# A message-passing network in eight passes: in three of them one operand of VectorE's sums is kept in PSUM instead of SBUF, and two buffers of the gated pass become single

## The edit

In `gate_out` the tiles `v_out` and `v_in` are no longer copied into SBUF; they stay in a PSUM bank `pv`, and the sixteen instructions of lines 1578 and 1585 read them there. To free that bank, `px` is halved to 512 columns: TensorE does products and transposes in two halves, and ScalarE copies each half in the same slot.

In `gated`, `new` moves from two SBUF tiles to one tile in PSUM (two banks). Lines 1697, 1699 and 1703 have one operand there; line 1701 writes its product into it. `agg` goes from two buffers to one to make room. So the zeroing of the next sums waits for the eviction of the group just before, and tanh waits until VectorE's four sums of the group before are done.

In `gcn_last`, the bias is copied once into a PSUM bank `pb`, and line 1862 reads it there.

```diff
@@ class Gates
-        self.v = {k: sb(f"v_{k}", [P, 2 * D], F32) for k in ("in", "out")}
@@ late_dve
-        for k in ("out", "in"):
-            link(dve.tensor_copy(self.v[k][:, :], pc[k]))
@@ gate_out
-        pG, px = ps("pG", [P, J, 2 * D], F32), ps("px", [P, GN], F32)
-        pc = {k: pG[:, 2 * i, :] for i, k in enumerate(("out", "in", "own"))}
+        pG, px = ps("pG", [P, J, 2 * D], F32), ps("px", [P, GH], F32)
+        pv = ps("pv", [P, 2, 2 * D], F32)
+        pc = {"out": pv[:, 0, :], "in": pv[:, 1, :], "own": pG[:, 0, :]}
@@ gate_out, tensor
-                        for j in range(J):
-                            c = slice(j * P, (j + 1) * P)
-                            pe.matmul(pG[:, j, :], fT[par][:, c], w.M["own"][:, :], start=True, stop=False)
-                            last = pe.matmul(pG[:, j, :], aT[par][:, c], w.M["out"][:, :], start=False, stop=True)
-                        last.then_inc(s_pG, 1)
-                        pe.wait_ge(s_nT, g + 1)
-                        pe.wait_ge(s_nx, g + 1)
-                        transposes(pe, px, nT[par], m.ident, range(J)).then_inc(s_px, 1)
+                        for k in range(H):
+                            for j in HALVES[k]:
...
+                            if k == H - 1:
+                                last.then_inc(s_pG, 1)
+                            else:
+                                pe.wait_ge(s_nT, g + 1)
+                            pe.wait_ge(s_nx, g * H + k + 1)
+                            transposes(pe, px, nT[par], m.ident, HALVES[k]).then_inc(s_px, 1)
@@ gate_out, vector
-                            last = dve.scalar_tensor_tensor(out=v[:, j, :], in0=w.v["out"][:, :],
+                            last = dve.scalar_tensor_tensor(out=v[:, j, :], in0=pv[:, 0, :],
...
-                            last = dve.scalar_tensor_tensor(out=v[:, j, :], in0=w.v["in"][:, :],
+                            last = dve.scalar_tensor_tensor(out=v[:, j, :], in0=pv[:, 1, :],
@@ gate_out, scalar
-                    if b:
-                        act.wait_ge(s_px, b[0] + 1)
-                        t.wait_free(act, "b", *b)
-                        act.copy(nx[b[1]][:, :], px[:, :]).then_inc(s_nx, 1)
+                        t.wait_free(act, "b", *a)
+                        for k in range(H):
+                            act.wait_ge(s_px, g * H + k + 1)
+                            act.copy(nx[par][:, k * GH:(k + 1) * GH], px[:, :]).then_inc(s_nx, 1)
@@ gated
-        agg = [sc.ps(f"agg{q}", [P, GN], F32) for q in range(2)]
-        pG = sc.ps("pG", [P, J, 2 * D], F32)
+        agg = [sc.ps("agg", [P, GN], F32)] * 2
+        pG, new = sc.ps("pG", [P, J, 2 * D], F32), sc.ps("new", [P, GN], F32)
@@ gated, tensor
-                    pe.wait_ge(s_ev, g + 1)
+                    pe.wait_ge(s_ev, g + 2)
@@ gated, vector
-                        linked(dve.tensor_tensor(d[par][:, :], nx[par][:, :], new[par][:, :], ALU.subtract))
+                        linked(dve.tensor_tensor(d[par][:, :], nx[par][:, :], new[:, :], ALU.subtract))
...
-                        linked(dve.tensor_tensor(xo[par][:, :], xt[par][:, :], new[par][:, :], ALU.add))
+                        linked(dve.tensor_tensor(xo[par][:, :], xt[par][:, :], new[:, :], ALU.add))
...
-                        linked(dve.tensor_tensor(d[par][:, :], d[par][:, :], gate[par][:, :], ALU.mult))
+                        linked(dve.tensor_tensor(new[:, :], d[par][:, :], gate[par][:, :], ALU.mult))
...
-                        linked(dve.tensor_tensor(xo[par][:, :], xo[par][:, :], d[par][:, :], ALU.add))
+                        linked(dve.tensor_tensor(xo[par][:, :], xo[par][:, :], new[:, :], ALU.add))
@@ gated, scalar
-                        act.activation(v3(new[par]), pG[:, :, D:2 * D], ACT.Tanh).then_inc(s_gate, 1)
+                        if not (isinstance(g, int) and g < 1):
+                            act.wait_ge(s_x, g * OWN)
+                        act.activation(v3(new), pG[:, :, D:2 * D], ACT.Tanh).then_inc(s_gate, 1)
@@ gcn_last
-        pn = ps("pn", [P, J, D], F32)
+        pn, pb = ps("pn", [P, J, D], F32), ps("pb", [P, D], F32)
@@ gcn_last, vector
-                        dve.tensor_tensor(v3(xt[par]), v3(xt[par]), b[:, None, :].to_broadcast([P, J, D]),
+                        dve.tensor_tensor(v3(xt[par]), v3(xt[par]), pb[:, None, :].to_broadcast([P, J, D]),
...
+                dve.tensor_copy(pb[:, :], b[:, :]).then_inc(s_pb, 1)
                 e.first(dve, rc)
+                dve.wait_ge(s_pb, 1)
```

More of the change, by code:

```diff
@@ L1063, in late_pe @@
         pe.matmul(pc["own"], self.ones[0:1, :], w.bg[:, :], start=False, stop=True).then_inc(self.s_p2, 1)
-        pe.wait_ge(self.s_d2, 11)
+        pe.wait_ge(self.s_d2, 9)
 def dense_in(nc, m, w, gates, x):
@@ L1525, in gate_out @@
                     stores_a=[(u, node_rows(m.U))], ready_a=lambda wait, g: wait(s_u, g + 2),
-                    stores_b=[(nx, node_rows(m.N))], ready_b=lambda wait, g: wait(s_nx, g + 2))
+                    stores_b=[(nx, node_rows(m.N))], ready_b=lambda wait, g: wait(s_nx, g * H + H + 1))
         with nc.Block() as block:
@@ L1555, in slot @@
                         pe.wait_ge(s_u, g + 1)
-                        for j in range(J):
-                            c = slice(j * P, (j + 1) * P)
-                            pe.matmul(pG[:, j, :], fT[par][:, c], w.M["own"][:, :], start=True, stop=False)
-                            last = pe.matmul(pG[:, j, :], aT[par][:, c], w.M["out"][:, :], start=False, stop=True)
-                        last.then_inc(s_pG, 1)
-                        pe.wait_ge(s_nT, g + 1)
-                        pe.wait_ge(s_nx, g + 1)
-                        transposes(pe, px, nT[par], m.ident, range(J)).then_inc(s_px, 1)
+                        for k in range(H):
+                            for j in HALVES[k]:
+                                c = slice(j * P, (j + 1) * P)
+                                pe.matmul(pG[:, j, :], fT[par][:, c], w.M["own"][:, :], start=True, stop=False)
+                                last = pe.matmul(pG[:, j, :], aT[par][:, c], w.M["out"][:, :], start=False, stop=True)
+                            if k == H - 1:
[4 more added lines that the diff above has]
+                            transposes(pe, px, nT[par], m.ident, HALVES[k]).then_inc(s_px, 1)
                 slots(pe, ahead, slot)
@@ L1612, in slot @@
                         if not (isinstance(g, int) and g < 2):
-                            act.wait_ge(s_px, g - 1)
+                            act.wait_ge(s_px, g * H - H)
                         act.activation(nT[par][:, :], fT[par][:, :], ACT.Identity, bias=w.cols["t"][:, :],
                                        scale=w.cols["s"][:, :]).then_inc(s_nT, 1)
-                    if b:
-                        act.wait_ge(s_px, b[0] + 1)
-                        t.wait_free(act, "b", *b)
-                        act.copy(nx[b[1]][:, :], px[:, :]).then_inc(s_nx, 1)
+                        t.wait_free(act, "b", *a)
+                        for k in range(H):
+                            act.wait_ge(s_px, g * H + k + 1)
+                            act.copy(nx[par][:, k * GH:(k + 1) * GH], px[:, :]).then_inc(s_nx, 1)
                 act.wait_ge(w.s_d2, 4)
@@ L1628, in gated @@
         sb, sem = sc.sb, sc.sem
-        agg = [sc.ps(f"agg{q}", [P, GN], F32) for q in range(2)]
-        pG = sc.ps("pG", [P, J, 2 * D], F32)
+        agg = [sc.ps("agg", [P, GN], F32)] * 2
+        pG, new = sc.ps("pG", [P, J, 2 * D], F32), sc.ps("new", [P, GN], F32)
         e = Edges(sc, m, "fwd", m.B, W_NODE, W_PLAIN, agg)
         norm = Norm(sc, m, scaled=True)
-        nx, xt, xo, aT, h, d, gate, new = ([sb(f"{n}{q}", [P, GN], F32) for q in range(2)]
-                                           for n in ("nx", "xt", "xo", "aT", "h", "d", "gate", "new"))
+        nx, xt, xo, aT, h, d, gate = ([sb(f"{n}{q}", [P, GN], F32) for q in range(2)]
+                                      for n in ("nx", "xt", "xo", "aT", "h", "d", "gate"))
         u = [sb(f"u{q}", [P, J * 2 * D], F32) for q in range(2)]
@@ L1831, in gcn_last @@
         agg = [ps(f"agg{p}", [P, GN], F32) for p in range(2)]
-        pn = ps("pn", [P, J, D], F32)
+        pn, pb = ps("pn", [P, J, D], F32), ps("pb", [P, D], F32)
         e = Edges(sc, m, "fwd", source, W_NODE, None, agg)
         own, aggS, xt, xo = ([sb(f"{n}{p}", [P, GN], F32) for p in range(2)] for n in ("own", "aggS", "xt", "xo"))
-        s_ev, s_pn, s_x, s_xb, s_order = (sem(n) for n in ("ev", "pn", "x", "xb", "order"))
+        s_ev, s_pn, s_x, s_xb, s_pb, s_order = (sem(n) for n in ("ev", "pn", "x", "xb", "pb", "order"))
         t = Traffic(sc, e, own=[(own, node_rows(source))],
```

## What the kernel has to compute

```python
x = x + gcn(h)                 # one layer, symmetric degree norm
x = x + rgcn(rgcn(h))          # two layers, four edge types
x = x + gated(h)               # batch norm, in and out sums, gates
x = x + gcn(gcn(gcn(h)))       # three layers
```

```python
a = concat(sum_in(f @ W_in * w_in), sum_out(f @ W_out * w_out))
fi, fn = split(a @ Wg_in + bg_in);  bz, bh = split(f @ Wg_out)
gate, new = sigmoid(fi + bz), tanh(fn + bh)
out = new + gate * (f - new)
```

## Baseline

| | us |
|---|---|
| median of 3 executions (lowest, highest) | 6596.49 (6595.43, 6599.3) |
| the profiled execution, whole | 6618.69 |
| its span from first to last instruction | 6617.0 |
| TensorE busy, share of the span | 5301.4, 80% |
| VectorE busy | 4190.1, 63% |
| ScalarE busy | 2898.3, 44% |
| GpSimd busy | 4697.2, 71% |
| mean granted TensorE clock | 0.893 |

### Its profile

The page is one execution under the profiler, slowest core; times in us unless marked ns, Lnnn a source line. Parts: engine busy times, 40 slices in busy tenths (PEclk is TensorE's granted clock), DMA queues, the critical chain, the costliest instruction groups (busy, mean ns, idle before and its releaser), DMA issues. The chain is left out here.

```text
span 6617.0 us, 108425 instructions
## 1 busy us (share of the span) xinstructions
PE 5301.4 (80%) x25729; PEld 3606.2 (54%) x25729; DVE 4190.1 (63%) x15189; ACT 2898.3 (44%) x6470; POOL 4697.2 (71%) x4402
## 2 busy tenths in 40 slices
PE   6888888265999899977777999799867767776776
PEld 4555555154666555545446777566545555554554
DVE  8999999276566444446667998688834334343444
ACT  5676676186677522224442222477723222321000
POOL 4888888733777577757766776677667767776776
PEclk9999999687999999988888999899978778787877
DMA  1000000165899798868775665688744434444555
GB/s 40 3 3 3 3 3 3 34 241 224 298 363 360 283 312 312 306 247 276 276 258 182 210 211 194 240 297 300 280 134 143 140 121 143 139 146 150 181 175 154
DMA packets 355623, 1222.81 MB, mean 185 GB/s; under 512 B 102862, under 2 KB 110432, under 8 KB 329908
## 3 DMA queue, kind: packets, MB, share of 16 engines
q1 hardware_dynamic: 216724, 982.46, 40.6%
q0 software_dynamic: 138784, 239.18, 14.5%
HBM read 597.10 MB, written 623.29 MB: 184 GB/s over the span
## 5 line engine op out<-in xcount | busy, mean ns | idle before, releaser
L731 POOL DMA_INDIRECT gath<-table_a,slots_fwd x1323 | 1322.6, 1000 | 496.2 <-issue 356.6
L731 POOL DMA_INDIRECT gath<-table_b,slots_fwd x882 | 910.2, 1032 | 327.3 <-issue 248.7
L731 POOL DMA_INDIRECT gath<-typed,slots_fwd x882 | 867.9, 984 | 372.2 <-issue 251.4
L282 POOL DMA_INDIRECT meta_fwd<-pay_fwd,idx x400 | 491.0, 1227 | 184.2 <-issue 183.3
L731 POOL DMA_INDIRECT gath<-table_b,slots_rev x441 | 489.6, 1110 | 172.3 <-issue 132.6
L282 POOL DMA_INDIRECT meta_rev<-pay_rev,idx x400 | 490.4, 1226 | 121.9 <-issue 121.9
L456 ACT ACTIVATE hotw<-hotc,part_fwd 125x128 bf16<-125x128 bf16 x1200 | 393.9, 391 | 341.7 <-DVE hotc L367 340.1
L477 PE MATMUL p_weights<-hot,hotw 125*128 125x392 bf16 x2400 | 466.7, 331 | 17.7 <-ACT hotw L456 2.0
L418 DVE CUSTOM_DVE_ANT_0 junk<-p_rank,hot 125x392 f32<-125x392 f32 x800 | 418.0, 559 | 31.1 <-PE p_rank L477 27.7
L826 PE MATMUL gcn_agg<-gcn_onehot,gath 128*128 128x128 f32 x1568 | 290.6, 311 | 169.1 <-DMA gath<-table_b,slots_fwd 86.1
L1820 ACT ACTIVATE gcn_h<-gcn_hb,dinv 128x128 f32<-128x128 f32 x784 | 239.7, 388 | 371.6 <-DVE gcn_hb L1796 360.0
(11 more groups left out here) (327 smaller groups left out, 13089.6 us busy)
## 6 DMA issues: line engine op xcount, KB each, us to landing
typed<-gcn_first_tab SPq DMA_DIRECT2D x49, 2048.0 KB
typed<-rgcn_first_tab SPq DMA_DIRECT2D x49, 2048.0 KB
gate_sums<-gate_out_u SPq DMA_DIRECT2D x49, 1024.0 KB
gated_u<-gate_sums SPq DMA_DIRECT2D x49, 1024.0 KB, 7.0
table_a<-dense_a SPq DMA_DIRECT2D x49, 512.0 KB, 2.7
x_state<-dense_x SPq DMA_DIRECT2D x49, 512.0 KB, 3.6
gcn_first_xt<-x_state SPq DMA_DIRECT2D x49, 512.0 KB
x_state<-gcn_first_xo SPq DMA_DIRECT2D x49, 512.0 KB
```

The costliest lines, as they stand in the source:

```text
L282: pool.indirect_dma_start(m.meta[s][:, :], bass.IndirectOffsetOnAxis(ap=idx[:, at:at + 1], axis=0), pay[s][:, c * UN + u, :], None).then_i ...
L731: pool.indirect_dma_start(self.m.gath[par][k][:, :], None, self.table, bass.IndirectOffsetOnAxis(ap=at, axis=0)).then_inc(self.s_gath[par] ...
```

## On the chip

The kernel now needs 1.6% less time.

The changed kernel takes 6495.7 us (median of 6 executions, 6488.56 to 6502.54) against 6597.9 for the kernel before on the same chip: a ratio of 0.9842, with a 95% interval of 0.9831 to 0.9853, 102 us less. The forecast was 6521, 76 us less. The profiled execution after lasted 6491.32 us (span 6489.6).

What follows compares the result with a forecast made beforehand. In the three passes GpSimd's gathers were taken as the bound, held while VectorE streams two SBUF operands. Gains of 37 + 28 + 11 = 76 us from 6618.69 gave 6542.7, times 0.9966 a median of 6521 us; range 6480 to 6566.

Steps and rivals of the forecast that it cites:

- the first rival: gated: slightly longer sums at lines 1697 and 1699 make line 1701 miss the gathers; whole 43.8 us lost, 6488; chance 0.19.
- operands aren't what holds the gathers: All three passes: long gathers come from the DMA queue or the table, so time stays at 6596 us; chance 0.06.
- gate_out, 37 forecast: gate_out: 49 groups at 11.97 us make 586.5 us, 37 less than 623.7.
- VectorE becomes the bound: gate_out: with gathers freed, VectorE's period of 11.92 us a group limits the pass, if its instructions keep their length.
- The bound of 39.6: gate_out: upper bound of the gain, 49 x 11.92 us, 39.6 less than now.
- The hand-over of 0.05: gate_out: 0.05 us a group added to VectorE's 11.92 for the hand-over between engines, giving 11.97.
- The cover of `nT`: gate_out: ScalarE has nT 1.03 us before TensorE needs it, halfway through its products.
- gcn_last, 28 forecast: gcn_last: line 1862 stops holding gathers, 30.3 us at most; 28 taken because the one-hots stay and meet gathers at other moments.
- gated, 11 forecast: gated: line 1701 still holds a gather in quick groups; only groups after a stall gain, 11 us, bounds nothing and 43.8.
- a reading 0.13 us after the start: All gathers: row numbers are read from SBUF about 0.13 us after start; that read waits while VectorE streams two SBUF operands.
- tanh's wait: gated: tanh waits for line 1703 of the group before, 1.24 us later; the square root's 1.43 idle leaves 0.19.
- The rivals of PSUM's price and of the clock: PSUM operands cost VectorE about 50 ns each, 6558 us, chance 0.1; gated's single buffers slow TensorE's clock, 6762, chance 0.06.

Runs made afterwards that it cites:

- extra_two_sbuf: Changed kernel plus an unused VectorE sum of 1024 columns, all three tiles in SBUF, per group of gcn_2 and gcn_3: 594.0 and 597.7 us, against 570.6 and 565.8.
- extra_one_psum: Changed kernel plus an unused VectorE sum of 1024 columns, one operand in PSUM, per group of gcn_2 and gcn_3: 569.5 and 570.1 us, against 570.6 and 565.8.
- halves_only: Kernel before with only gate_out's transposes in two halves, v_out and v_in still in SBUF: gate_out 629.6 us against 623.7, ratio 1.0042 to the kernel before.
- gated_new_sbuf: Changed kernel with gated's single tile new back in SBUF, same buffers and waits: gated 614.2 us against 582.1, ratio 0.9938 to the kernel before.
- gated_one_sbuf: Changed kernel with gated's four sums reordered so each has an operand in PSUM: gated 560.8 us, median 6487.28 against 6507.5 for the changed kernel on that chip.

## Review

### Why the prediction held, point by point

**The number.** The measured 6495.7 lies in the range of 6480 to 6566, but below the forecast's own 6505 to 6540. The range covers it only because it reached down for the first rival, and that rival's reason, longer sums, did not come: lines 1698 and 1700 take 1211 and 1213 ns, where 1697 and 1699 took 1218 and 1219. That much is luck.

**The mechanism** was right. In all three passes the lines that got an operand in PSUM hold no gather any more; `extra_two_sbuf` against `extra_one_psum` shows it in a pass where nothing else changes, and `halves_only` and `gated_new_sbuf` show that nothing else in the diff gains. The rival that operands aren't what holds the gathers fell.

**gate_out, 37 forecast, 47.6 measured.** The step that VectorE becomes the bound was right: after the first groups it no longer waits ahead of line 763, and its period is 11.78. The mis-sized term is that period, for which I took 11.97, with 11.92 as the floor. I had read 11.92 from one group, as if an instruction that no wait precedes were at its own length. But the one-hot of 1024 columns in that group took 0.91 (timeline of VectorE before):

```profile
4080.57 0.91 DVE L777 TENSOR_SCALAR gate_out_onehot_all<-iota,gate_out_val 128x1024 f32<-128x1024 f32 x1
```

After the change it takes 0.79 to 0.81. Of the 49 one-hots of before, nine took 0.91 to 0.92, and in each of these a gather had started 0.54 to 0.56 us ahead of it and ended 0.4 us inside it; the others took 0.80 to 0.84. So I read the 0.1 as VectorE's wait for that gather. The sixteen instructions became no longer in PSUM but 4 ns shorter each (478 and 480 ns before, 474 and 476 after), 0.06 a group. 49 x (11.97 - 11.78) = 9.3 us, which is the miss but for 1.3. The bound of 39.6 was therefore none. The hand-over of 0.05 and the wait of GpSimd for TensorE's sums didn't come: GpSimd's idle time in this pass is still nearly all issue, and what keeps it at VectorE's pace is the one gather a group that the one-hot holds by 0.5 us (9 x 1.245 = 11.2, and 0.5 makes 11.7). I read this as a balance, since a GpSimd that ran ahead would meet the one-hot earlier and be held longer; no run tested it. The cover of `nT` held: after 15.5 us for a constant tile at its start, TensorE waited 4.3 us in the whole pass.

**gcn_last, 28 forecast, 28.7 measured.** Right, with its reason: the one-hots stayed.

**gated, 11 forecast, 27.7 measured.** The step that failed is "the next starts at 4553.64 and reads at 4553.77. Line 1701 starts at 4553.66, 0.11 earlier, and holds it": the loss was to move along and stay. The runs don't bear out a reading 0.13 us after the start. In the trace after, 20 gathers start 0.01 to 0.21 us ahead of line 1702 and each takes 0.94 or 0.95, as the one of 4457.01; the 25 that start 0.53 or 0.54 us into it take 1.50 to 1.52. What decides is whether VectorE is already reading when the gather starts. The 0.13 was the delay from the release to where an undisturbed gather would be, and says nothing on the moment of capture. The trace of before could have told. In gcn_last four gathers started 0.01 to 0.12 us ahead of line 1862, which has two SBUF operands, and would by the 0.13 have read inside it; each took 0.94 or 0.95, where the one of the earlier trace rows, 0.04 inside, took 1.99. One of the four (timelines of GpSimd and VectorE before):

```profile
6033.59 0.94 POOL L731 DMA_INDIRECT gath<-table_a,slots_fwd  x1 [0.30 <-issue]
6033.61 1.24 DVE L1862 TENSOR_TENSOR gcn_last_xt<-gcn_last_xt,w_l_b 128x1024 f32<-128x1024 f32 x1
```

The held gather of 4552.39 in the earlier trace rows had started 0.02 ahead of line 1699, but inside the end of line 1697, and the two follow each other without a gap. So in a quick group after the change, the gather ahead of line 1702 goes free and the loss shrinks, but it doesn't vanish: where gathers fall inside line 1702, they lose 0.56 each. Summed over the parts above 0.945 of all gathers, the pass still loses 15 us beside line 1702 and 16 beside the one-hots. The first rival, which had the whole 43.8 go, was too high by the first of these; a loss like the second stands in gcn_2 too, against which the 43.8 is counted (431.88 - 441 x 0.945 = 15). `gated_one_sbuf` then took the 15 beside line 1702 away, and 6 more.

**tanh's wait** came as worked out: tanh starts at the end of line 1704 after 1.17 us of waiting (1.24 forecast), the square root's idle time sinks from 1.43 to 0.15 (0.19 forecast), and VectorE's period in quick groups is 4457.03 - 4445.73 = 11.30, as the 11.31 of before. `gated_new_sbuf` bounds what the waits cost at some 7 us.

**The rivals of PSUM's price and of the clock** fell. A product and sum takes 474 to 476 ns with a PSUM operand against 478 to 480, a sum of 1024 columns 1213 against 1219. The Trainium skill (Perfetto Trace Analysis, Optimizing Scalar/DVE Operations) gives about 60 ns for an access of VectorE to SBUF and about 125 for one to PSUM; the traces of this kernel show no such difference where one of two operands moves. The granted clock in gated rose to 0.96.

### What to carry to other kernels

Where GpSimd's transfers pace a pass, look at what VectorE reads while they start: give each large VectorE instruction at most one operand in SBUF, and check the one-hots too, not only the sums. A longer instruction that doesn't hold (1275 ns) was worth more than a short one that does (746), where VectorE had slack (busy 39% of gcn_2). And a period read from one group is the length of that group, with its disturbances in it: take the mean of the line's groups, or the shortest, before it is called a floor; a rule on when something is held is to be tried on all rows of the trace that could refute it.

### What the hardware showed that I had not expected

- The hold is taken at the gather's start, to about 0.01 us in these records, and ends with VectorE's instruction: of the gathers held by line 1702, each ended 0.80 to 0.82 us after it, whenever it had begun (4446.27 + 1.51 = 4447.78, and line 1702 ended at 4446.96).
- Sums without a gap between them hold as one: before the change, seven gathers that started inside line 1697 took 2.75 to 2.77, to the end of line 1699. A gap of 0.03 us ends it: 45 gathers of gated before started inside the last 0.15 us of line 1701, and line 1703 did not hold them (0.97 at most). One gather, at 4513.82, started inside line 1697 and took only 0.95, so that line 1699 did not hold it; why is open.
- A one-hot with a single SBUF tensor as operand holds gathers as well. The Trainium skill (SBUF — State Buffer, Who interferes with whom) states that for the fast two-port mode of such an instruction, and none for at most one SBUF input outside it. The runs fit this: read from PSUM, the one-hot takes 1275 ns instead of 746, and the longest gather in the two passes takes 0.96 us. Whether the mode holds the gathers or the place of the operand does, they don't separate, since both changed at once.
- Where VectorE writes doesn't matter to these gathers: with the result in PSUM the gather took 1.89 us against 1.84, having started 0.15 us into the sum against 0.19.
